# Two-layer cross-attention: weight loads, the finishing of G and GpSimd's row additions in another order

### Which function is being tuned?

```python
def _cma(x1, x2, ...):                      # a: x2 = ctx, v: x2 = fside
    x1n, x2n = _ln(x1, ln1_g, ln1_b), _ln(x2, ln2_g, ln2_b)
    q, k, v = x1n @ Wq + bq, x2n @ Wk + bk, x2n @ Wv + bv
    attn = softmax(einsum('bqe,bke->bqk', q, k) * e ** -0.5)
    return einsum('bqk,bke->bqe', attn, v) @ Wo + bo
output = out_a + out_v + text               # text: x (32,256,512); ctx, fside: (32,256,256)
x = _ln(output, ln_g, ln_b) @ fc_W + fc_b + output
return x + attention_1(x, ctx)              # Wq..Wo, bq..bo of layer 1, no layer norm
```

### What does the change do?

Six edits, all of the start (up to the end of batch 0's first attention):

- qk_v is loaded ahead of batch 0.
- G_scaled is gone: take_G writes the scaled G back into its PSUM bank, and high_M does for each quarter the high part and the shift in place. M_split counts quarters, and fold_M for v waits for each quarter of a's.
- Batch 0's keys are turned into A0 and A1, its queries go to F1 and F2, and m to F2.
- TensorE: spread_key_row(1) comes after fold_M(0), turn_x(0) after the first half of v's fold_O, fold_row behind half of attention 1's fold_M.
- VectorE: the key bias and the raw m sums of v come ahead of batch 0's statistics, sum_m(1) ahead of low_x(0), and sum_raw_m(2) ahead of batch 1's statistics.
- GpSimd: the additions of rows 2 and 3 of a and of its key rows come after normalise_batch(0).

```diff
             load_weights("vo", 0, "a", (0, 1))
+            load_weights("qk", 1, "v", (0, 1))
             load_batch(0)
-            load_weights("qk", 1, "v", (0, 1))
             load_weights("vo", 1, "v", (0, 1))
...
+                        if n > 0:
+                            pe.wait_ge(s["M_split"], ND * (n - 1) + j + 1)
                         mm = fold(G_bank[n][j][:, 0:KEY_WIDTH], ...
...
             fold_M(0, "a")
+            spread_key_row(1)
             fold_O_chunks(0, "a", (0, 1))
             fold_O_chunks(0, "a", (2, 3))
-            spread_key_row(1)
-            pe.wait_ge(s["G_taken"], 1)
             fold_M(1, "v")
+            pe.wait_ge(s["key_bias_ready"], 2)
+            fold_O(1, "v", 0)
             pe.wait_ge(s["O_split"], 1)
             turn_x(0)
-            pe.wait_ge(s["key_bias_ready"], 2)
-            fold_O(1, "v", 0)
             fold_O(1, "v", 1)
-            pe.wait_ge(s["G_taken"], 2)
+            pe.wait_ge(s["xT0_split"], 1)
+            pe.wait_ge(s["xT1_split"], 1)
             fold_m(0, "a")
             fold_m(1, "v")
-            pe.wait_ge(s["M_split"], 1)
-            pe.wait_ge(s["xT0_split"], 1)
-            pe.wait_ge(s["xT1_split"], 1)
-            project(A0, "a", xT).then_inc(s["q_a_done"], 1)
+            project(F1, "a", xT).then_inc(s["q_a_done"], 1)
+            pe.wait_ge(s["M_split"], 2 * ND)
             turn_keys(0)
-            pe.wait_ge(s["M_split"], 2)
             pe.wait_ge(s["m_copied"], 2)
-            project(A1, "v", xT).then_inc(s["q_v_done"], 1)
+            project(F2, "v", xT).then_inc(s["q_v_done"], 1)
...
             scores(A2, "a", kT["a"]).then_inc(s["s_a_done"], 1)
+            fold_M_half(2, "1", 0)
             pe.wait_ge(s["O_split"], 2)
             fold_row("v", row_part)
-            fold_M_half(2, "1", 0)
...
                 for j in range(ND):
-                    act.activation(M[k][:, HI, j, :], G_scaled[:, j, :], ACT.Identity,
+                    act.wait_ge(s["m_step"], SUM_STEPS * n + j + 1)
+                    act.activation(M[k][:, HI, j, :], G_of(n, j), ACT.Identity,
                                    scale=column(k + "_g1", j), bias=level[k][:, j:j + 1])
-            def shift_G(n, k):
-                for j in range(ND):
-                    act.wait_ge(s["m_step"], SUM_STEPS * n + j + 1)
-                    act.activation(G_scaled[:, j, :], G_scaled[:, j, :], ACT.Identity, scale=column(k + "_g1", j),
+                    act.activation(G_of(n, j), G_of(n, j), ACT.Identity, scale=column(k + "_g1", j),
                                    bias=level[k][:, j:j + 1]).then_inc(s["M_high"], 1)
...
             scale_rows(0, "a")
+            take_key_row(1, "v")
             high_M(0, "a")
-            shift_G(0, "a")
             high_O(0, "a")
-            take_key_row(1, "v")
...
-                    last = dve.tensor_tensor(G_scaled[:, j, :], G_of(n, j), key_scale[k][:, 0:C], ALU.mult)
+                    last = dve.tensor_tensor(G_of(n, j), G_of(n, j), key_scale[k][:, 0:C], ALU.mult)
...
             low_M(0, "a")
+            take_key_bias(1, "v")
+            sum_raw_m(1, "v")
+            scale_raw_m(1, "v")
             take_moments_of_keys(0)
             take_moments_of_queries(0)
             finish_moments(0)
-            take_key_bias(1, "v")
             split_O(0, "a")
-            sum_raw_m(1, "v")
-            scale_raw_m(1, "v")
             take_G(1, "v")
+            sum_m(1, "v")
             low_x(0)
-            sum_m(1, "v")
             low_M(1, "v")
...
             low(flat(pT["v"], LO), A2[:, :], flat(pT["v"], HI), "pT_v", 1)
+            sum_raw_m(2, "1")
             take_moments_of_keys(1)
...
             low(flat(cT["a"], LO), A0[:, :], flat(cT["a"], HI), "c_a", 1)
-            sum_raw_m(2, "1")
...
-            add_rows(0)
-            add_key_rows(0)
+            add_rows(0, (0, 1))
             place_key_bias(2, "1")
             normalise_batch(0)
+            add_rows(0, (2, 3))
+            add_key_rows(0)
             add_rows(1)
             add_key_rows(1)
```

More of the change, by code:

```diff
@@ L108, in build_kernel @@
             m_part = {k: sb(f"m_part_{k}", [P, C], on=folding) for k in ("a", "v")}
-            G_scaled, key_term = sb("G_scaled", [P, ND, C], on=folding), sb("key_term", [P, KEY_WIDTH], on=folding)
+            key_term = sb("key_term", [P, KEY_WIDTH], on=folding)
         def pair(name, k):
@@ L188, in build_kernel @@
         G_bank, H_bank = [[A0, A1, A2, F0], [A0, A1, A2, F0], [F0, F1]], [[F1, F2], [N0, N1], [F2, F0]]
-        u_bank, small_bank, small_at = N0, [A1, A1, F1], [0, 4, 0]
+        u_bank, small_bank, small_at = N0, [F2, F2, F1], [0, 4, 0]
         row_bank, fc_row_bank = {"v": N0, "1": F0}, N1
@@ L194, in x_banks, with key_banks @@
             return (F1, F2) if n == 0 else (N0, N1)
+        def key_banks(n):
+            return (A0, A1) if n == 0 else (N0, N1)
         def G_of(n, j):
@@ L275, in fold_v_was_read @@
             engine.wait_ge(s["qk_step"], 3)
-            engine.wait_ge(s["M_split"], 2)
+            engine.wait_ge(s["M_split"], 2 * ND)
         def fold_1_was_read(engine):
@@ L438, in turn_keys @@
                 pe.wait_ge(s["xT0_split"], n + 1)
-                turn(x_banks(n)[0], turned_keys(a_hat)).then_inc(s["kT_a_done"], 1)
+                turn(key_banks(n)[0], turned_keys(a_hat)).then_inc(s["kT_a_done"], 1)
                 pe.wait_ge(s["v_hat_ready"], n + 1)
                 pe.wait_ge(s["xT1_split"], n + 1)
-                turn(x_banks(n)[1], turned_keys(v_hat)).then_inc(s["kT_v_done"], 1)
+                turn(key_banks(n)[1], turned_keys(v_hat)).then_inc(s["kT_v_done"], 1)
             def fold(out, left, right, width, chunks=range(NE)):
@@ L572, in _ @@
             pe.wait_ge(s["M_high"], 2 * ND + 1)
-            pe.wait_ge(s["M_split"], 3)
+            pe.wait_ge(s["M_split"], 2 * ND + 1)
             fold_O(2, "1", 1, (0,))
@@ L778, in high_keys @@
             def high_keys(n):
-                for k, bank in zip("av", x_banks(n)):
+                for k, bank in zip("av", key_banks(n)):
                     high_k(k, bank, n + 1)
@@ L893, in _ @@
             high_M(1, "v")
-            shift_G(1, "v")
             high_O(1, "v")
@@ L898, in _ @@
             fold_v_was_read(act)
-            high_q("a", A0, 1)
+            high_q("a", F1, 1)
             high_keys(0)
@@ L902, in _ @@
             high_rows("v", v_hat, 1)
-            high_q("v", A1, 1)
+            high_q("v", F2, 1)
             scale_fc_rows()
@@ L1164, in take_G @@
                 dve.wait_ge(s["G_done"], n + 1)
-                if n > 0:
-                    dve.wait_ge(s["M_split"], n)
                 dve.wait_ge(s["qk_step"], 2 * n + 1)
@@ L1182, in sum_m @@
                         dve.wait_ge(s["m_step"], SUM_STEPS * n + j)
-                    dve.scalar_tensor_tensor(out=m_part[k][:, :], in0=G_scaled[:, j, :], scalar=column(k + "_b1", j),
+                    dve.scalar_tensor_tensor(out=m_part[k][:, :], in0=G_of(n, j), scalar=column(k + "_b1", j),
                                              in1=m_part[k][:, :], op0=ALU.mult, op1=ALU.add).then_inc(s["m_step"], 1)
@@ L1191, in low_M @@
                     dve.wait_ge(s["M_high"], ND * n + j + 1)
-                    ins = dve.tensor_tensor(M[k][:, LO, j, :], G_scaled[:, j, :], M[k][:, HI, j, :], ALU.subtract)
-                ins.then_inc(s["M_split"], 1)
+                    dve.tensor_tensor(M[k][:, LO, j, :], G_of(n, j), M[k][:, HI, j, :],
+                                      ALU.subtract).then_inc(s["M_split"], 1)
             def sum_rows(target, chunk, weight, done):
@@ L1270, in _ @@
             fold_v_was_read(dve)
-            low_q("a", A0, 1)
+            low_q("a", F1, 1)
             low_keys(0)
-            low_q("v", A1, 1)
+            low_q("v", F2, 1)
             softmax_bias("a", A2, 1)
@@ L1466, in place_key_bias, with add_rows @@
                                  column(k + "_bk").unsqueeze(2)).then_inc(s["bk_ready"], 1)
-            def add_rows(n):
+            def add_rows(n, chunks=range(NE)):
                 part = row_part if n < 2 else row1_part
                 pool.wait_ge(s["bias_rows_loaded"], 48)
-                for e, step in enumerate(ROW_ADDS[n]):
+                for e in chunks:
+                    step = ROW_ADDS[n][e]
                     if step > 1:
```

### What did one profiled run look like?

The page is one execution under the profiler, slowest core; times in us unless marked ns, Lnnn a source line. Parts: engine busy times, 40 slices in busy tenths (PEclk is TensorE's granted clock), DMA queues, the critical chain, the costliest instruction groups (busy, mean ns, idle before and its releaser), DMA issues.

```text
span 214.4 us, 3712 instructions; the slowest of 8 cores (212.2 to 214.4 us)
## 1 busy us (share of the span) xinstructions
PE 202.3 (94%) x1348; PEld 179.5 (84%) x1348; DVE 147.5 (69%) x356; ACT 100.5 (47%) x216; POOL 108.1 (50%) x122
## 2 busy tenths in 40 slices
PE   7999299999999979999999999999999999979993
PEld 7764299999999768998998988998999798758872
DVE  0369983955669967589848788757947676766662
ACT  2029433658857524556515564440574463233420
POOL 4027599145293397698614668904349403480400
PEclk9999759999999999999999999999999999999999
DMA  5899999800030001720240032030001310000013
GB/s 144 261 280 318 307 325 342 260 30 2 5 98 0 3 0 23 193 83 0 51 148 0 12 89 98 3 98 2 2 0 52 98 49 3 0 0 0 0 52 147
DMA packets 9819, 19.15 MB, mean 89 GB/s; under 512 B 837, under 2 KB 4933, under 8 KB 9802
## 3 DMA queue, kind: packets, MB, share of 16 engines
q1 hardware_dynamic: 9802, 18.92, 29.4%
HBM read 16.82 MB, written 2.10 MB: 88 GB/s over the span
## 4 chain that ended last, share of the span: by engine, by line
PE 69%; DVE 11%; DMA 8%; ACT 5%; SPq 4%; issue 2%; DVEq 0%; POOL 0%; ACTq 0%
PE bank L369 42%; PE bank L418 9%; PE bank L390 9%; PE bank L449 8%; DMA t_raw_qk<-qk_v 8%; DVE t_Wfc L1207 2%; SPq L294 1%; DVE t_u_part L1200 1%; ACT t_row_slots L818 1%; DVE t_m_raw L1149 1%; ACT t_probs L789 1%; DVE t_exp_bias L1050 1%; DVE t_top L1039 1%; PE bank L515 1%; DVE t_stats L1084 1%
## 5 line engine op out<-in xcount | busy, mean ns | idle before, releaser
L449 PE MATMUL bank<-t_raw_qk 128*128 128x128 f32 (+2 forms) x160 | 25.1, 322 | 4.2 <-DMA t_raw_qk<-qk_v 3.8
L449 PEld LDWEIGHTS bank<-t_raw_qk 128*128 128x128 f32 x160 | 23.3, 215 | 6.3 <-issue 4.7
L369 PE MATMUL bank<-t_Wfc,t_oT 128*128 128x512 f32 x96 | 23.7, 399 | 1.2 <-ACT t_oT L757 1.2
L369 PEld LDWEIGHTS bank<-t_Wfc,t_oT 128*128 128x128 f32 x96 | 17.6, 188 | 5.6 <-ACT t_oT L757 1.8
L449 PE MATMUL bank<-t_raw_vo 128*128 128x128 f32 (+1 forms) x144 | 22.1, 311 | 0.1
L449 PEld LDWEIGHTS bank<-t_raw_vo 128*128 128x128 f32 x144 | 17.6, 192 | 3.8 <-issue 3.3
L1476 POOL TENSOR_TENSOR t_row_part<-t_row_part,t_row_slots 128x512 f32<-128x512 f32 x8 | 10.4, 1302 | 9.8 <-ACT t_row_slots L802 9.4
L1457 POOL TENSOR_TENSOR t_y<-t_y,t_bias 128x512 f32<-128x512 f32 x6 | 7.6, 1286 | 14.5 <-DVE t_shift L1069 14.5
L418 PE MATMUL bank<-t_Wvo_a,t_cT_a 128*128 128x512 f32 x48 | 12.6, 398 | 1.3 <-DVE t_cT_v L1011 1.3
L1444 POOL TENSOR_TENSOR t_x_bias<-t_x_in,t_bias_attn 128x512 f32<-128x512 f32 x8 | 10.9, 1382 | 4.4 <-ACT t_bias_attn L832 4.4
L418 PE MATMUL bank<-t_Wvo_v,t_cT_v 128*128 128x512 f32 x48 | 12.5, 395 | 0.0
(11 more groups left out here) (223 smaller groups left out, 497.9 us busy)
## 6 DMA issues: line engine op xcount, KB each, us to landing
t_ctx_in<-ctx SPq DMA_DIRECT2D x8, 256.0 KB, 4.4
t_x_in<-x SPq DMA_DIRECT2D x4, 512.0 KB, 4.4
t_raw_qk<-qk_a SPq DMA_DIRECT2D x4, 384.0 KB, 6.6
t_raw_vo<-vo_a SPq DMA_DIRECT2D x2, 768.0 KB, 10.1
t_raw_qk<-qk_v SPq DMA_DIRECT2D x2, 768.0 KB, 15.4
t_raw_vo<-vo_v SPq DMA_DIRECT2D x2, 768.0 KB, 17.4
t_raw_qk<-qk SPq DMA_DIRECT2D x2, 768.0 KB, 20.0
t_raw_vo<-vo SPq DMA_DIRECT2D x2, 768.0 KB, 19.5
```

What stands on the lines that cost most here:

```text
L369: mm = pe.matmul(out, left(h, c), right(g, c), start=c == 0 and (h, g) == (HI, HI), stop=c == chunks - 1 and (h, g) == last)
L449: mm = pe.matmul(out[:, at:end], left(e), right(e)[:, at:end], start=e == 0, stop=e == NE - 1)
```

### How long did it take before?

| | before |
|---|---|
| median of 3 runs (lowest, highest) | 217.02 us (215.78, 217.66) |
| profiled execution: time, span of the slowest core | 216.43 us, 214.4 us |
| TensorE busy | 202.3 us (94% of the span) |
| VectorE, ScalarE, GpSimd busy | 147.5, 100.5, 108.1 us |
| TensorE's longest waits | 3.8 us for qk_v, 1.3 for c_v's low part, 1.2 for oT |
| DMA issues: batch 0's x, ctx, fside | 512, 256, 256 KB |
| DMA issues: qk_v, vo_v | 2 of 768 KB each |

### What was expected?

TensorE was taken to bound the kernel almost everywhere, with its longest wait, for v's qk weights, removed. From 217.0 us, 4.0 gained at the start and 0.3 given back later made 213.3 us, range 211.7 to 216.0.

### What happened to the run time?

New time over old: 0.9893, so faster.

| | before | after |
|---|---|---|
| median of 5 runs (lowest, highest) | 216.85 us (215.78, 217.66) | 214.38 us (213.16, 215.06) |
| ratio, 95% interval | 1 | 0.9893 [0.9861, 0.9926] |
| profiled execution: time, span of the slowest core | 216.43 us, 214.4 us | 213.51 us, 211.5 us |
| TensorE busy | 202.3 us | 201.7 us |
| start of batch 0's attention output on TensorE, median of the 8 cores | 75.25 us | 71.03 us |

The kernel is 1.1% faster, 2.5 us. The last two lines, read from each core's trace, split the change in two: 4.2 us are gained up to batch 0's attention output, and 0.5 to 2.0 us are lost behind it.

A forecast was written before the change was run, and what follows sets the result against it.

The forecast's parts named there:

- the side that was forecast: Whole kernel: faster by over 1%, chance 0.76; within 1% 0.18; slower by over 1% 0.06.
- The first term: Start, through v's two vo fold halves with turn_x between: they end near 39.8 instead of 43.82, 4 us gained.
- The second: Later stages: they shift along, since VectorE, ScalarE and TensorE all move together; 0.3 us given back.
- The clock's share: Fold behind the wait for v's qk weights: 10.15 us at half clock; a halving counted as about 2.7 us.
- The x_hat and GpSimd terms: Batch 0: x_hat near 34 instead of 30, ahead of turn_x at 35; GpSimd's row sums end at 50, not 48.5.
- Finishing G in its banks: v's first fold: gated on G's splitting, estimated done by 22.4 us, bank by bank, so hidden.
- the slower rival: Start: shared queues, qk_v still near 25.6 at half clock, x_hat 37, row sums 53: 218.3 us; over 1% slower 0.06.
- The risk named in the prediction: Wait for vo_v: the 2.1 us gap halves the clock once more, about 2.7 us return, time 216 us.
- The prediction's reading that 2.1 us of idle time is too short for a fall: Wait for vo_v: 2.1 us idle is shorter than the roughly 2.8 us after which the clock fell before.

### Why was the prediction right, and which step was off?

The prediction was 213.3 us with a range of 211.7 to 216.0; 214.38 us was measured, in the range and on the side that was forecast. The sum was a gain of 4.0 us at the start and a loss of 0.3 later. The first term held: up to batch 0's attention output the gain was 4.2 us in the median of the cores and 4.9 on the slowest. The second was too small: 1.0 us in the median, 0.5 to 2.0 over the cores, 2.0 on the slowest. On the slowest core both came out larger than forecast and partly made up for each other, so the time lies as near to the forecast as it does partly by luck.

**Main cause, shown.** TensorE no longer stands idle for v's qk weights, and its clock no longer halves there. On the slowest core the wait went from 3.83 us to none and the fold behind it from 10.15 to 7.38 us, against a new wait of 1.65 us for vo_v (2.1 was forecast), and the last fold of v ended at 38.9 us (39.8 was forecast) instead of 43.8. With all edits but the load order (qk_v behind batch 0 again) the kernel took 218.04 and 218.42 us, slower than the 216.5 us before the change, so the gain needs the load order. With qk_v loaded ahead of batch 0 and nothing else changed, v's query projection started 1.1 us earlier, of 4.35 with the whole change; this load order alone shortened the cores' spans by 1.7 us in the mean, against 2.6 for the whole change. So the other edits are needed as well: in the old order TensorE waits up to 3.2 us for the normalised x, which the new order covers with half of the vo fold, and VectorE's sums for v come 1 us too late. Neither part has the whole gain by itself.

**The clock's share.** The prediction put 2.7 us of the loss down to the half clock. With matmuls of ones put into the wait, and the weights landing no earlier, the fold took 7.31 to 7.38 us on five of six cores, and the kernel became 0.7% faster (1.5 us): right in kind, and the size holds for the core that waits longest. Four of the eight cores had 9.02 us for the fold before, so 1.6 us each. The Trainium skill, "TensorE: Matmul & The Clock Gate", section "HAM oscillation — how this bites in real kernels", says of a kernel whose matmuls come in bursts that its waits for DMA between them make the next burst start at the half clock. The trace of the slowest core before agrees, with a granted clock of 0.50 in the fold behind the wait; other waits here were not followed by it (last section).

**The x_hat and GpSimd terms.** The prediction had x_hat (batch 0's normalised x) near 34 us, ahead of its turn on TensorE at 35, and GpSimd's first row sums ending at 50 us instead of 48.5, but harmless. In the trace x_hat was done at 32.2 and turned at 34.3 without a wait, and the row sums ended at 47.8, 0.6 us earlier than before. Finishing G in its banks held nothing up: v's fold began as soon as TensorE was free, at 21.63. With that the slower rival fell too (v's weights still landing near 25.6, 218.3 us); the prediction gives no sum for its price. What G in its banks, the other banks and the later row additions bring one by one was not tried.

**The step that failed: "The later stages shift along, since VectorE, ScalarE and TensorE all move together", with 0.3 us given back.** It left out GpSimd and the load queue, and the term measured 1.0 us in the median of the cores and 2.0 on the slowest. Attention 1's raw sums (2.0 us) now stand ahead of batch 1's statistics on VectorE, so the statistics and GpSimd behind them came only 2.5 us earlier while TensorE came 4.9 us earlier. The load of batch 2's keys (its ctx and fside) waits, through layer 1's context on the same queue, for GpSimd's last row sum. VectorE then waited 3.44 us for the keys and TensorE 1.72 us for VectorE. Two independent edits show it: with the raw sums back in their old place (four cores), and with batch 2's keys issued ahead of layer 1's context (eight cores, in each of two executions), the part behind the attention output, 138.6 to 140.0 us in the changed kernel, was 137.9 to 138.3 us, as in the kernel before. The second of them was timed at a ratio of 0.9757 to the kernel before, against the change's 0.9893; 1 us of that difference is the median loss in the profiled execution, and how the rest divides is open. On a core whose wait for the keys was 2.29 us, in the run with all edits but the load order, the clock fell behind it too and 4 us were lost; how often that happened to the changed kernel is not known.

**The risk named in the prediction, a second fall of the clock in the wait for vo_v.** It was weighed as a case for the whole kernel. The runs show it as one for single cores: in three of the five runs of the changed kernel the slowest core had a granted clock of 0.992 in the mean, and these were the three slower ones (214.38, 214.47, 215.06 us; the other two 213.16 and 213.51, their slowest cores at 1.00). Those three left no trace, so it stays open behind which wait the clock fell. In a trace of the kernel with batch 2's keys issued earlier, the one core with such a mean clock took 5.44 us for half of the vo fold, instead of 3.81, behind a wait of 2.91 us: 1.6 us, where the prediction had 2.7 for it. The prediction's reading that 2.1 us of idle time is too short for a fall, because the clock fell some 2.8 us into the long wait, did not hold: with the raw sums back in their old place it fell behind 2.01 us of waiting on one core. The trace of the kernel before spoke against it as well, on cores that the prediction did not read: on core 0 a wait of 1.38 us was followed by a slowed fold, on core 6 one of 2.07 us by 9.02 us.

### What carries over to other kernels?

When a wait at the start is removed, follow every engine to the next point where they meet, the slow helper and the load queue too: an engine that comes only half as much earlier as the others becomes the next wait, as GpSimd's row sums did here for a load that had nothing to do with them. Let no load stand behind one that waits for a slow engine, if it has its own buffer free. And read all cores, not the slowest alone: the time is that of the slowest one, whose loads and waits can differ from the others' by some us, and edits that gain together may each gain little, or lose, alone.

### What did the runs show of the hardware that was not expected?

The same load ends at different times on the eight cores of one execution. In the kernel before, qk_v let the fold begin at 24.4 us on one core and at 25.8 on another. The wait for it differs more, 0.8 to 3.8 us, since the cores were also done with their earlier work at different times. The wait for vo_v was none to 1.65 us after, and up to 2.91 us in another execution.

The length of the wait alone does not decide whether the clock falls. On core 0 of the kernel before it fell during a wait of 1.38 us (one line of TensorE, and a window with the granted clock of 0.76):

```profile
24.87 8.85 PE L449 MATMUL bank<-t_raw_qk 128*128 128x128 f32 x64 [1.38 <-DMA t_raw_qk<-qk_v]
...
24.00:25.00 1.00, 0.13 (x1) 0.16 (x1) 1.00 (x4) 1.00 (x3) 0.08 (x1) 0.76 0.91 280
```

On core 6 of the same execution the clock was still 1.00 from 25 to 26 us, with the fold begun at 24.80 behind a wait of 2.07 us, and 0.57 from 26 to 27. With the raw sums of attention 1 back in their old place, a wait of 2.01 us was followed by half of a vo fold at 5.44 us, and one of 1.99 us on another core by 3.81 us. With the load order undone, a wait of 2.49 us left v's first fold at 7.38 us, and one of 2.59 us on another core was followed by 9.02 us.
